# Scores on row tiles and weighing on column tiles in an audio-tower kernel, with small work moved to GpSimd and ScalarE and the lists of all engines rewritten

## The chip, the cores and the metric

One Trainium2 chip, all 8 of its cores, each with 4 of the 32 batches; no core talks to another. The metric is the time of one launch in device microseconds, taken from the slowest core, as the median of several runs.

## The reference

```python
h = tok(x, chan_w, chan_b, conv_w, marker)            # (32, 1024, 48) -> (32, 129, 128)
h = h + attn(layernorm(h), qkv_w, qkv_b, out_w, out_b)
h = h + ffn(layernorm(h), Wg, bg, W1, b1, W2, b2)

# tok: each 8 x 48 patch of the series is embedded by a folded convolution,
#      a position table is added, one marker row is put ahead of the 128 tokens
# attn: 8 heads of 16; rope on each half of a head; full softmax over 129 keys
scores = einsum("bqhd,bkhd->bhqk", q, k) / sqrt(16)
attn = einsum("bhqk,bkhd->bqhd", softmax(scores), v).reshape(b, l, 128) @ out_w.T + out_b
# ffn: 8 experts of 128 -> 128 (gelu) -> 128, all computed; the two best by
#      logits = x @ Wg + bg are mixed with a softmax over the two
```

All of it is float32.

## The kernel before

The kernel is one block with a list of instructions written out by hand for each engine, and semaphores between them. Nothing plans the order: what stands next in an engine's list runs next, once what it waits for has come.

**Stages.** The convolution weights are folded with the channel weights (VectorE, GpSimd and ScalarE each a share) while they arrive by DMA; `embed` (line 1119) makes each batch's tokens `h`. Each batch is normalized, transposed, and projected to q, k, v. Rope is one product of VectorE per projection (`take`, 712): the projection with bias times cos, a second one with swapped weights ("qp", "kp") times sin, and the sum of both. Projections go in three units: batch 0, batch 1, batches 2 and 3 together (`UNITS`, 305). Then comes attention batch by batch, with the experts (`hidden` 1292, `expert_out` 1304) behind it, in two groups of two batches. The four marker rows (one a batch) go a way of their own through attention (`marker_scores` 1237 to `marker_out` 1263) and form a fifth tile `MT` in the second group.

**Heads.** 128 features lie on 128 partitions, 16 to a head, and two neighbouring heads, 32 partitions, are a pair; 4 pairs in all. A score product of one pair `r` (`score`, 1179) has the 128 x 128 block `q_pad[:, b, r, :]` as the stationary operand: q of this pair on its 32 partitions, zeros on the other 96. The moving operand is `k_pair[:, :, b, :]`, 2 x 129 columns, in which the first half has k only on even heads and the second only on odd ones (ScalarE's `pair`, 479). One product so gives both heads' scores, negated, in PSUM bank `r`. `q_pad` is filled with zeros by VectorE at the start (664), and q is written to it pair by pair: pairs 0 and 1 by VectorE (`add_low_queries`, 728), 2 and 3 by GpSimd (`add_high_queries`, 390).

**Softmax.** VectorE's `lows` (735) takes the row minima of a pair's scores, ScalarE's `exps` (487) the exponentials of both heads with their sums; this frees bank `r` for the next batch. TensorE transposes each head's 128 x 128 probabilities (`transpose_probs`, 1191) into bank 4 (pairs 0, 1) or 5 (pairs 2, 3). VectorE's `take_pT` (742) copies a bank, 512 columns, to SBUF; both copies of a batch are VectorE's.

**Weighing.** `weigh(b, r)` (1214) makes two products for one pair. The stationary operand is `v_matrix(b, i)` (248), 128 columns wide, zero but for the 16 columns of head `i`; the moving one is that head's transposed probabilities. All eight of a batch, and a ninth for the marker key (`marker_v`, 1230), add up in one bank. `v_head`, which holds these matrices, is zeroed by GpSimd in two parts (359, 376), the second behind the folding. VectorE makes `marker_v` (`weigh_marker`, 765), takes the reciprocals of the sums (`inverse_sums`, 750) and spreads them to 16 columns a head (`spread_sums`, 757); TensorE transposes these (`transpose_sums`, 1205), ScalarE copies them (`take_recT`, 503), and `norm` (777) multiplies. `project_out` (1232), `add_out` (785), the second normalization (`second_stats` 834, `second_mean`, `second_eps`, GpSimd's `second_root` 441, `second_norm` 790) and `transpose_x2` (1268) lead to the experts.

**Order.** TensorE's list (1387 to 1468) interleaves, pair by pair, transposes of batch b, scores of batch b+1 and weighing of batch b-1; VectorE's is at 942 to 1093, ScalarE's at 552 to 626, GpSimd's at 413 to 457. The part of TensorE's loop:

```python
for b in range(1, NB):
    for r in range(PAIRS):
        transpose_probs(b, r)
        ...
            if b + 1 < NB:
                score(b + 1, r)
            weigh(b - 1, r)
```

## Time and profile before

| | us |
|---|---|
| median of 3 runs (71.8, 71.93, 72.77) | 71.93 |
| the profiled execution | 71.44 |
| span of its slowest core | 69.7 |
| spans of the eight cores | 68.9 to 69.7 |
| TensorE, VectorE, ScalarE, GpSimd busy in that span | 62.7, 52.5, 38.5, 31.8 |

The span runs from the first to the last instruction of a core; the profiled execution's own time has 1.74 us more around it. Times in the trace are us from the start of the span, on core 3, the slowest. PE is TensorE's matmul side, PEld its weight loads, DVE is VectorE, ACT ScalarE, POOL GpSimd. Two records of TensorE stand for one float32 product (two passes), one for a transpose.

### The profile page before, as it was taken

The page shows a single profiled execution, that of the slowest core. Times are in us where ns is not written, and L with a number is a line of the kernel's source. Part 1 is how long each engine was busy: PE and PEld are TensorE (multiplying, and loading weights), DVE is VectorE, ACT ScalarE, POOL GpSimd, SP SyncE. Part 2 cuts the span into 40 slices and gives each one's busy share as a digit, 9 for nine tenths or more (in the row PEclk, how much of TensorE's full clock was granted, in tenths as well). Part 3 has the DMA queues.
Part 4 walks back from the last instruction along what each step waited for, and adds up shares of the span by engine and source line. Part 5 has one row for each costly group of instructions (what it writes and reads, how often), then busy time and mean ns, then how long its engine had stood idle before and what let it go on. Part 6 is the DMA issues. An engine that isn't in the chain of part 4 may idle for free.

```text
span 69.7 us, 1551 instructions; the slowest of 8 cores (68.9 to 69.7 us)
## 1 busy us (share of the span) xinstructions
PE 62.7 (90%) x429; PEld 55.7 (80%) x429; DVE 52.5 (75%) x199; ACT 38.5 (55%) x143; POOL 31.8 (46%) x68
## 2 busy tenths in 40 slices
PE   5993699989997899999999999999999999999910
PEld 2362699977984578999989999999998999999900
DVE  2934698176899997999999896897987489846630
ACT  2543562045253995694978793205675587557620
POOL 6734488985078734389000302002373554523650
PEclk9999956999999999999999999999999999999999
DMA  0898999997200000000000000000000000200002
GB/s 2 172 164 197 274 301 299 335 331 286 78 6 9 0 5 0 0 5 0 0 9 0 0 0 0 0 0 0 0 5 9 0 0 0 75 0 0 0 1 75
DMA packets 3591, 4.59 MB, mean 66 GB/s; under 512 B 504, under 2 KB 3328, under 8 KB 3584
## 3 DMA queue, kind: packets, MB, share of 16 engines
q1 hardware_dynamic: 3576, 4.51, 23.1%
q8 instruction: 3, 0.05, 0.3%
q14 instruction: 4, 0.03, 0.2%
q10 hardware_dynamic: 8, 0.00, 0.0%
HBM read 4.24 MB, written 0.26 MB: 65 GB/s over the span
## 4 chain that ended last, share of the span: by engine, by line
PE 67%; DVE 9%; DMA 8%; issue 4%; POOL 3%; ACT 2%; SPq 2%; POOLq 1%; DVEq 0%; ACTq 0%
PE banks L1227 10%; PE banks L1301 9%; PE banks L1312 8%; PE banks L1115 8%; DMA conv_sb<-convw 8%; PE banks L1189 8%; PE banks L1200 5%; PE banks L1126 3%; PE banks L1168 3%; POOL h L457 2%; DVE q_pad L732 2%; DVE low L738 2%; DVE rope_a L716 2%; ACT side_y L541 2%; DVE rope_b L716 2%
## 5 line engine op out<-in xcount | busy, mean ns | idle before, releaser
L352 POOL TENSOR_TENSOR rstd<-var_eps,power 128x1 f32<-128x1 f32 (+1 forms) x10 | 5.6, 558 | 18.7 <-DVE var_eps L844 14.8
L499 ACT ACTIVATE probs<-banks,low 128x129 f32<-128x129 f32 x32 | 11.4, 382 | 2.6 <-DVE low L738 2.6
L1312 PEld LDWEIGHTS banks<-w_sb,hid 128*128 128x128 f32 x80 | 11.6, 191 | 0.8
L457 POOL TENSOR_TENSOR h<-h,side_y 128x128 f32<-128x128 f32 x18 | 8.2, 455 | 8.5 <-ACT side_y L541 7.8
L1312 PE MATMUL banks<-w_sb,hid 128*128 128x128 f32 x80 | 12.1, 275 | 0.0
L532 ACT ACTIVATE hid<-banks,main_sb 128x256 f32<-128x256 f32 (+1 forms) x16 | 7.6, 476 | 5.7 <-PE banks L1301 5.3
L1301 PE MATMUL banks<-x2T,w_sb 128*128 128x256 f32 (+1 forms) x32 | 9.8, 387 | 0.0
L1189 PE MATMUL banks<-k_pair,q_pad 128*128 128x258 f32 x32 | 9.7, 383 | 0.0
L939 DVE SCALAR_TENSOR_TENSOR h<-banks,gate,h 128x128 f32<-128x128 f32 (+1 forms) x24 | 7.5, 337 | 2.8 <-PE banks L1312 2.4
L1227 PE MATMUL banks<-probsT,v_head 128*128 128x128 f32 x64 | 9.5, 275 | 0.0
L1227 PEld LDWEIGHTS banks<-probsT,v_head 128*128 128x128 f32 x64 | 8.7, 191 | 0.6 <-issue 0.2
L1115 PEld LDWEIGHTS banks<-conv_sb,early_sb 128*128 128x128 f32 x42 | 7.1, 257 | 2.5 <-DMA conv_sb<-convw 2.1
L1115 PE MATMUL banks<-conv_sb,early_sb 128*128 128x128 f32 x42 | 7.4, 350 | 1.7 <-DMA conv_sb<-convw 1.7
L738 DVE TENSOR_REDUCE low<-banks 128x2 f32<-128x258 f32 x16 | 6.6, 420 | 0.7 <-PE banks L1189 0.6
L499 ACT ACTIVATION_READ_ACCUMULATOR probs<-banks,low 128x1 f32 x32 | 7.0, 218 | 0.0
L680 DVE SCALAR_TENSOR_TENSOR weff<-conv_sb,early_sb,weff 128x128 f32<-128x128 f32 x14 | 5.1, 428 | 2.2 <-DMA conv_sb<-convw 2.2
L1200 PE MATMUL banks<-main_sb,probs 128*128 128x128 f32 x32 | 6.2, 274 | 0.0
L541 ACT ACTIVATE side_y<-banks,gate 128x128 f32<-128x128 f32 x16 | 5.8, 364 | 0.3 <-PE banks L1312 0.2
L558 ACT ACTIVATE folded<-conv_sb,early_sb 128x128 f32<-128x128 f32 x8 | 3.2, 400 | 4.5 <-DMA conv_sb<-convw 4.4
L747 DVE COPY probsT<-banks 128x512 f32<-128x512 f32 x8 | 5.4, 681 | 0.0
L1189 PEld LDWEIGHTS banks<-k_pair,q_pad 128*128 128x128 f32 x32 | 4.9, 191 | 0.2 <-issue 0.2
L1103 PE MATMUL banks<-const-bfloat16-1.0 128*128 128x512 bf16 x10 | 4.2, 576 | 0.8 <-PEq L1527 0.8
(142 smaller groups left out, 123.1 us busy)
## 6 DMA issues: line engine op xcount, KB each, us to landing
conv_sb<-convw SPq DMA_DIRECT2D x8, 192.0 KB, 5.5
w_sb<-w SPq DMA_DIRECT2D x2, 512.0 KB, 8.2
x_sb<-xt SPq DMA_DIRECT2D x4, 192.0 KB, 6.9
out<-h SPq DMA_DIRECT2D x2, 128.0 KB
wqkv_sb<-wqkv SPq DMA_DIRECT2D x1, 192.0 KB, 6.9
rope_sb<-rope SPq DMA_DIRECT2D x1, 192.0 KB, 7.4
b_sb<-b2bd SPq DMA_DIRECT2D x1, 192.0 KB, 8.2
main_sb<-main SPq DMA_DIRECT2D x1, 87.5 KB, 6.3
```

The lines of the kernel that those rows point to most:

```text
L457: pool.tensor_tensor(h[:, t, :], h[:, t, :], side_y[:, k % 2, :], ALU.add).then_inc(side_added, 1)
L499: ins = nc.scalar.activation(probs[:, s, i, :], bank(r)[:, e * KEYS:(e + 1) * KEYS], ACT.Exp, bias=low[:, s, i:i + 1], scale=-1.0, accum_o ...
L532: nc.scalar.activation(hid[:, n % HID_BUFS, 0:cols], bank(e % 2)[:, 0:cols], ACT.Gelu, bias=const("b1")[:, e:e + 1]).then_inc(gelu_done, 1)
L541: nc.scalar.activation(side_y[:, k % 2, :], bank(SIDE_BANK[k % 2])[:, 0:HID], ACT.Copy, scale=scale).then_inc(side_taken, 1)
L738: v.tensor_reduce(low[:, b % 2, 2 * r:2 * r + 2], bank(r)[:, 0:2 * KEYS].rearrange("p (e k) -> p e k", e=2), AX.X, ALU.min).then_inc(low_d ...
L939: v.scalar_tensor_tensor(out=h[0:rows, t, :], in0=main_of(n, t, rows), scalar=gate_of(t, e, rows), in1=h[0:rows, t, :], op0=ALU.mult, op1= ...
L1115: mm(bank(4)[:, 0:HID], c.to_broadcast([P, P]), conv_sb[:, d, j, :], start=(j == 0 and d == 0), stop=False)
L1189: mm(bank(r)[:, 0:2 * KEYS], q_pad[:, b, r, :], k_pair[:, :, b, :], start=True, stop=True).then_inc(scored, 1)
L1200: ins = nc.tensor.transpose(bank(4 + n)[:, (at + e) * P:(at + e + 1) * P], probs[:, b % 2, 2 * r + e, 0:TOKENS], ident)
L1227: mm(bank(PV_BANK[b])[:, 0:TOKENS], v_matrix(b, i), probsT[:, s, i, :], start=(i == 0), stop=False)
L1301: mm(bank(e % 2)[:, 0:cols.stop - cols.start], w1_sb[:, e, :], x2T[:, cols], start=True, stop=True).then_inc(hid_ready, 1)
L1312: return mm(dst, hid[:, n % HID_BUFS, i * P:(i + 1) * P], w2_sb[:, e, :], start=True, stop=True)
```

## The change

- q is no longer padded. One addition over 128 partitions writes `q_all` for a whole unit: VectorE for units 0 and 2, GpSimd for unit 1. The zero fill of `q_pad` goes.
- `scores(b, pairs)` makes the scores of two pairs in a row, each a product over the 32 partitions of its pair only: 32 x 128 stationary, 32 x 258 moving. Its waits all stand ahead of the first.
- `v_head` holds 32 columns a head (16 of them zeros). `weigh(b)` makes all eight products of a batch in one go, even heads first: each has a stationary operand of 32 columns and writes 32 partitions of the bank. The marker's product stays whole. GpSimd zeroes `v_head` in one fill (1024 columns in place of 4224), and its other fills move ahead of the folding.
- `weigh_marker` and `spread_sums` move from VectorE to GpSimd.
- For batches 0 to 2 the copy of the second bank of transposed probabilities moves to ScalarE; VectorE keeps both copies of batch 3.
- The lists of all four engines are rewritten around this. ScalarE's copy of the swapped weights comes after two small operations of the marker.

The diff, cut:

```diff
 rope_b = sb("rope_b", [P, 2, NB, TOKENS])
-q_pad = sb("q_pad", [P, NB, PAIRS, TOKENS])
+q_all = sb("q_all", [P, NB, TOKENS])
 k_all = sb("k_all", [P, NB, KEYS])
 k_pair = sb("k_pair", [P, 2, NB, KEYS])
-v_head = sb("v_head", [P, NB * HEADS * HID + P])
+v_head = sb("v_head", [P, NB * HEADS * 2 * HD])
 v_sb = sb("v_sb", [P, NB, HID])
 low = sb("low", [P, 2, HEADS])
...
 def v_matrix(b, i):
-    at = (b * HEADS + i) * HID
-    return v_head[:, at:at + HID]
+    at = (b * HEADS + i) * 2 * HD - HD * (i % 2)
+    return v_head[:, at:at + 2 * HD]
 def v_rows(b):
-    at = b * HEADS * HID
-    return v_head[:, at:at + HEADS * VSTEP].rearrange("p (i c) -> p i c", c=VSTEP)[:, :, 0:HD]
+    at = b * HEADS * 2 * HD
+    return v_head[:, at:at + HEADS * 2 * HD].rearrange("p (i c) -> p i c", c=2 * HD)[:, :, 0:HD]
 def gates(g):
...
     pool.memset(logits[:, :, :], 0.0)
-    half = NB * HEADS * HID // 2
-    pool.memset(v_head[:, 0:half], 0.0)
+    pool.memset(v_head[:, :], 0.0).then_inc(pool_set, 1)
     pool.wait_ge(var_done, 1)
     inverse_root(0, slice(MT, MT + 1), NB, rstd_done)
+    pool.memset(attT_m[:, :], 0.0)
+    pool.memset(gate[:, :, :], 0.0)
+    pool.memset(x2[:, MT, :], 0.0)
+    pool.memset(x2T[:, NB * TOKENS + NB:], 0.0)
+    pool.memset(hid[:, :, GT + NB:], 0.0).then_inc(pads_set, 1)
     for d in range(1, POOL_D):
...
                                cb_folded[:, d, :], ALU.add).then_inc(cb_sum_done, 1)
-    pool.memset(v_head[:, half:], 0.0).then_inc(pool_set, 1)
-    pool.memset(attT_m[:, :], 0.0)
-    pool.memset(gate[:, :, :], 0.0)
-    pool.memset(x2[:, MT, :], 0.0)
-    pool.memset(x2T[:, NB * TOKENS + NB:], 0.0)
-    pool.memset(hid[:, :, GT + NB:], 0.0).then_inc(pads_set, 1)
     def add_keys(u):
...
+    def add_queries(u):
         pool.wait_ge(taken["q"], u + 1)
         pool.wait_ge(taken["qp"], u + 1)
-        pool.tensor_tensor(q_block(r, u), rope_block(rope_a, 0, r, u), rope_block(rope_b, 0, r, u),
-                           ALU.add).then_inc(q_high_done, 1)
-        pool.wait_ge(q_high_done, 2 * u + r - 1)
+        b = slice(*UNITS[u])
+        pool.tensor_tensor(q_all[:, b, :], rope_a[:, 0, b], rope_b[:, 0, b], ALU.add).then_inc(q_done, 1)
+    def weigh_marker(b):
+        s = b % 2
+        if b == 0:
+            pool.wait_ge(setup_taken, 1)
+        if b >= 2:
+            pool.wait_ge(pv_done, b - 1)
+        pool.wait_ge(exp_done, PAIRS * (b + 1))
+        pool.tensor_tensor(marker_v[:, s, :].rearrange("p (i d) -> p i d", d=HD),
+                           vm_rows[:, :].rearrange("p (i d) -> p i d", d=HD),
+                           probs[:, s, :, TOKENS:KEYS].to_broadcast([P, HEADS, HD]),
+                           ALU.mult).then_inc(marker_v_done, 1)
+    def spread_sums(b):
+        s = b % 2
+        pool.wait_ge(inverse_done, b + 1)
+        if b >= 2:
+            pool.wait_ge(recT_ready, b - 1)
+        pool.tensor_copy(rec[:, s, :].rearrange("p (i d) -> p i d", d=HD),
+                         sums[:, s, :].rearrange("p (i a) -> p i a", a=1)
+                         .to_broadcast([P, HEADS, HD])).then_inc(rec_done, 1)
     def add_obias(g):
...
     pool.tensor_scalar(xn[:, 2, :], h[:, 2, :], mean_var[:, 0, 2, 0:1], rstd[:, 0, 2:3],
                        ALU.subtract, ALU.mult).then_inc(xn_done, 1)
-    add_high_queries(0, 2, xn_done, 3)
     first_root(3)
     add_keys(1)
-    add_high_queries(0, 3, k_done, 2)
-    add_high_queries(1, 2, q_high_done, 2)
-    add_high_queries(1, 3, q_high_done, 3)
+    add_queries(1)
     pool.wait_ge(obias_done, 1)
     pool.wait_ge(marker_xn, 1)
     pool.tensor_tensor(h[0:NB, MT, :], h[0:NB, MT, :], obias[0:NB, :], ALU.add).then_inc(m_biased, 1)
     add_keys(2)
-    add_high_queries(2, 2, k_done, NB)
-    add_high_queries(2, 3, q_high_done, 5)
+    weigh_marker(0)
+    spread_sums(0)
     add_obias(0)
     add_obias(1)
     for u in range(len(UNITS)):
         pool.wait_ge(var2_done, n + 1)
         inverse_root(1, slice(t, t + 1), NB if t == MT else P, rstd2_done)
-    for n in range(TILES - 1):
+    weigh_marker(1)
+    spread_sums(1)
+    second_root(0)
+    weigh_marker(2)
+    spread_sums(2)
+    second_root(1)
+    weigh_marker(NB - 1)
+    spread_sums(NB - 1)
+    for n in range(2, TILES - 1):
         second_root(n)
     for k in range(GROUPS * SIDE_STEPS):
         if k == 2:
...
+    def take_pT(b):
+        act.wait_ge(pT_ready[1], b + 1)
+        if b >= 2:
+            act.wait_ge(pv_done, b - 1)
+        nc.scalar.copy(probsT[:, b % 2, PAIRS:].rearrange("p i t -> p (i t)"), bank(5)).then_inc(pT_taken[1], 1)
     def take_recT(b):
         act.wait_ge(recT_ready, b + 1)
...
-        for r in range(PAIRS):
-            if b >= 1 and r == 2:
-                take_recT(b - 1)
-            if b + 1 < NB:
-                exps(b + 1, r)
-            if b == NB - 1 and r == 0:
-                nc.scalar.activation(warm_act[:, :], one, ACT.Gelu)
-            if b == NB and r == 0:
-                take_x2T(0)
-        if b == 0:
+    for b in range(1, NB):
+        exps(b, 0)
+        exps(b, 1)
+        if b > 1:
+            take_recT(b - 2)
+        take_pT(b - 1)
+        exps(b, 2)
+        if b == 1:
             marker_exp()
+        exps(b, 3)
+    nc.scalar.activation(warm_act[:, :], one, ACT.Gelu)
+    take_recT(NB - 2)
+    take_x2T(0)
+    take_recT(NB - 1)
     for e in range(EXPERTS):
         gelu(0, e)
...
     take("q", 0)
     first_eps(2)
     take("qp", 0)
-    add_low_queries(0, 0)
+    add_queries(0)
     embed(3)
-    add_low_queries(0, 1)
     first_stats(3)
     take("k", 1)
     first_mean(3)
+    take("kp", 1)
     first_eps(3)
-    take("kp", 1)
-    lows(0, 0)
     take("q", 1)
     take("qp", 1)
+    lows(0, 0)
+    lows(0, 1)
     first_norm(3)
-    lows(0, 1)
-    add_low_queries(1, 0)
-    add_low_queries(1, 1)
     lows(0, 2)
+    lows(0, 3)
     dve.wait_ge(setup_ready, 2)
     v.tensor_tensor(obias[:, :], bank(OBIAS_BANK)[:, 0:HID], const("ob"), ALU.add).then_inc(obias_done, 1)
     take("k", 2)
     take("kp", 2)
     take("q", 2)
     lows(1, 0)
     lows(1, 1)
-    take_pT(0, 0)
     take("qp", 2)
+    take_pT(0)
+    add_queries(2)
     lows(1, 2)
-    add_low_queries(2, 0)
-    add_low_queries(2, 1)
     lows(1, 3)
-    take_pT(0, 1)
-    inverse_at = inverse_sums(0)
-    weigh_marker(0)
-    spread_sums(0, inverse_at)
+    inverse_sums(0)
     marker_max()
     lows(2, 0)
     lows(2, 1)
-    take_pT(1, 0)
+    take_pT(1)
+    norm(0)
     lows(2, 2)
     lows(2, 3)
-    norm(0)
-    take_pT(1, 1)
-    inverse_at = inverse_sums(1)
-    weigh_marker(1)
-    spread_sums(1, inverse_at)
+    inverse_sums(1)
     inverse_at = marker_inverse()
+    add_out(0)
...
     lows(3, 0)
+    lows(3, 1)
     normed_at = marker_norm(inverse_at)
-    lows(3, 1)
+    stats_at = second_stats(0, P)
     marker_own(normed_at)
-    add_out(0)
-    take_pT(2, 0)
-    stats_at = second_stats(0, P)
+    take_pT(2)
+    mean_at = second_mean(0, P, stats_at)
+    norm(1)
+    second_eps(0, P, mean_at)
     lows(3, 2)
-    mean_at = second_mean(0, P, stats_at)
-    inverse_at = inverse_sums(2)
-    second_eps(0, P, mean_at)
     lows(3, 3)
-    spread_sums(2, inverse_at)
-    norm(1)
-    take_pT(2, 1)
-    weigh_marker(2)
+    inverse_sums(2)
+    add_out(1)
+    stats_at = second_stats(1, P)
     second_norm(0)
-    add_out(1)
+    mean_at = second_mean(1, P, stats_at)
+    take_pT(3)
+    second_eps(1, P, mean_at)
     marker_copy()
-    take_pT(3, 0)
-    stats_at = second_stats(1, P)
-    mean_at = second_mean(1, P, stats_at)
-    second_eps(1, P, mean_at)
+    take_pT(3, 1)
+    norm(2)
+    second_norm(1)
     marker_heads()
-    second_norm(1)
-    norm(2)
-    take_pT(3, 1)
-    inverse_at = inverse_sums(NB - 1)
-    spread_sums(NB - 1, inverse_at)
+    inverse_sums(NB - 1)
     add_out(NB - 2)
-    weigh_marker(NB - 1)
     stats_at = second_stats(NB - 2, P)
+    mean_at = second_mean(NB - 2, P, stats_at)
+    second_eps(NB - 2, P, mean_at)
...
-    def score(b, r):
+    def scores(b, pairs=range(PAIRS)):
         u = min(b, LAST_UNIT)
-        if r == 0:
-            pe.wait_ge(pair_done, 2 * (u + 1))
-        pe.wait_ge(*((q_low_done, 2 * u + r + 1) if r < 2 else (q_high_done, 2 * u + r - 1)))
-        if b == 0:
-            pe.wait_ge(*((taken["q"], 1), (taken["qp"], 1), (taken["v"], 1), (taken["qp"], 2))[r])
-        else:
-            pe.wait_ge(exp_done, PAIRS * (b - 1) + r + 1)
-        mm(bank(r)[:, 0:2 * KEYS], q_pad[:, b, r, :], k_pair[:, :, b, :], start=True, stop=True).then_inc(scored, 1)
+        pe.wait_ge(pair_done, 2 * (u + 1))
+        pe.wait_ge(q_done, u + 1)
+        for r in pairs:
+            if b == 0:
+                pe.wait_ge(*((taken["q"], 1), (taken["qp"], 1), (taken["v"], 1), (taken["qp"], 2))[r])
+            else:
+                pe.wait_ge(exp_done, PAIRS * (b - 1) + r + 1)
+        for r in pairs:
+            c = slice(2 * HD * r, 2 * HD * (r + 1))
+            mm(bank(r)[:, 0:2 * KEYS], q_all[c, b, :], k_pair[c, :, b, :], start=True, stop=True).then_inc(scored, 1)
...
-    def weigh(b, r):
+    def weigh(b):
         s = b % 2
-        pe.wait_ge(pT_taken[r // 2], b + 1)
-        if r == 0:
-            if b == 0:
-                pe.wait_ge(taken["v"], len(UNITS))
-            elif b == 1:
-                pe.wait_ge(attT_done, b)
-            elif b == 2:
-                pe.wait_ge(exp_done, PAIRS * (NB - 1) + PV_BANK[b] + 1)
-        for i in (2 * r, 2 * r + 1):
-            mm(bank(PV_BANK[b])[:, 0:TOKENS], v_matrix(b, i), probsT[:, s, i, :], start=(i == 0), stop=False)
-        if r == PAIRS - 1:
-            pe.wait_ge(marker_v_done, b + 1)
-            mm(bank(PV_BANK[b])[:, 0:TOKENS], marker_v[:, s, :], ident, start=False, stop=True).then_inc(pv_done, 1)
+        for half in range(2):
+            pe.wait_ge(pT_taken[half], b + 1)
+        if b == 0:
+            pe.wait_ge(taken["v"], len(UNITS))
+        elif b == 1:
+            pe.wait_ge(attT_done, b)
+        elif b == 2:
+            pe.wait_ge(exp_done, PAIRS * (NB - 1) + PV_BANK[b] + 1)
+        for e in range(2):
+            for r in range(PAIRS):
+                i, c = 2 * r + e, slice(2 * HD * r, 2 * HD * (r + 1))
+                mm(bank(PV_BANK[b])[c, 0:TOKENS], v_matrix(b, i), probsT[:, s, i, :], start=(e == 0), stop=False)
+        pe.wait_ge(marker_v_done, b + 1)
+        mm(bank(PV_BANK[b])[:, 0:TOKENS], marker_v[:, s, :], ident, start=False, stop=True).then_inc(pv_done, 1)
...
-    score(0, 0)
     project("q", 1)
     project("qp", 1)
-    score(0, 1)
+    scores(0, (0, 1))
     project_v(1)
-    score(0, 2)
+    scores(0, (2, 3))
     transposes(2)
     pe.wait_ge(xnT_taken, 2)
     pe.wait_ge(wo_in, 16)
     pe.wait_ge(bv_done, 1)
     mm(bank(OBIAS_BANK)[:, 0:HID], bv_wide[:, :], wo_sb[:, :], start=True, stop=True).then_inc(setup_ready, 1)
-    score(0, 3)
     for name in ("k", "kp", "q"):
         project(name, 2)
     transpose_probs(0, 0)
-    score(1, 0)
     transpose_probs(0, 1)
-    score(1, 1)
+    scores(1, (0, 1))
     project("qp", 2)
-    score(1, 2)
     project_v(2)
     transpose_probs(0, 2)
-    score(1, 3)
     transpose_probs(0, 3)
...
     for b in range(1, NB):
-        for r in range(PAIRS):
-            transpose_probs(b, r)
-            if b == 1 and r == 0:
-                weigh(0, 0)
-                score(2, 0)
-            else:
-                if b + 1 < NB:
-                    score(b + 1, r)
-                weigh(b - 1, r)
-            if r == 0 and b == 3:
-                project_out(1)
-                marker_transpose()
-            if r == 1 and b == 2:
-                project_out(0)
-            if r == 2:
-                transpose_sums(b - 1)
-                if b == 3:
-                    marker_values()
+        transpose_probs(b, 0)
+        transpose_probs(b, 1)
+        if b >= 2:
+            project_out(b - 2)
+        if b + 1 < NB:
+            scores(b + 1, (0, 1))
+        else:
+            marker_transpose()
+        transpose_sums(b - 1)
+        weigh(b - 1)
+        transpose_probs(b, 2)
+        transpose_probs(b, 3)
+        if b + 1 < NB:
+            scores(b + 1, (2, 3))
+        if b == NB - 1:
+            marker_values()
     transpose_x2(0)
-    weigh(NB - 1, 0)
-    weigh(NB - 1, 1)
     project_out(NB - 2)
     marker_out()
     gate_logits(0)
     hidden(0)
     transpose_sums(NB - 1)
-    weigh(NB - 1, 2)
-    weigh(NB - 1, 3)
+    weigh(NB - 1)
     hidden(1)
```

## Rows read from the trace of the kernel before

**Rows 1.** The page, part 1: busy us, share of the span, instructions.

```profile
PE 62.7 (90%) x429; PEld 55.7 (80%) x429; DVE 52.5 (75%) x199; ACT 38.5 (55%) x143; POOL 31.8 (46%) x68
```

**Rows 2.** The chain of waits, in order of time: start us, us, what.

```profile
24.65 1.13 PE banks L1168 x4
...
29.28 0.89 PE banks L1243 x8
...
30.39 0.45 PE banks L1227 x4
30.84 0.44 PE banks L1189 x2
31.28 0.22 PE banks L1200 x2
...
42.62 0.81 PE banks L1260 x8
...
48.08 0.43 PE banks L1301 x2
```

**Rows 3.** Window: length; PE, PEld, DVE, ACT, POOL busy (instructions); granted clock; DMA.

```profile
24.65:49.63 24.98, 24.98 (x189) 23.57 (x190) 22.25 (x86) 15.70 (x73) 7.06 (x15) 1.00 0.00 1
```

**Rows 4.** The same chain, at the first stall of the experts.

```profile
51.79 0.56 POOL rstd L352
```

**Rows 5.** Groups by line, window 24.65 to 49.63: busy us, mean ns, idle before.

```profile
L1227 PE MATMUL banks<-probsT,v_head 128*128 128x128 f32 x64 | 9.5, 275 | 0.0
...
L1189 PE MATMUL banks<-k_pair,q_pad 128*128 128x258 f32 x24 | 7.2, 381 | 0.0
...
L747 DVE COPY probsT<-banks 128x512 f32<-128x512 f32 x8 | 5.4, 681 | 0.0
...
L761 DVE COPY rec<-sums 128x128 f32<-128x128 f32 x4 | 1.4, 352 | 0.0
...
L732 DVE TENSOR_TENSOR q_pad<-rope_a,rope_b 32x256 f32<-32x256 f32 x2 | 1.2, 620 | 0.0
...
L772 DVE TENSOR_TENSOR marker_v<-vm_rows,probs 128x128 f32<-128x128 f32 x4 | 1.1, 284 | 0.0
```

**Rows 6.** Timeline of TensorE around line 1134: weight loads, then matmuls.

```profile
14.14 0.53 PEld L1126 LDWEIGHTS banks<-weff,x_sb 128*128 128x128 f32 x4
14.79 0.13 PEld L1134 LDWEIGHTS banks<-main_sb,xn 4*128 4x128 f32 x1
...
14.03 0.83 PE L1126 MATMUL banks<-weff,x_sb 128*128 128x128 f32 x6
14.79 0.22 PE L1134 MATMUL banks<-main_sb,xn 4*128 4x4 f32 x1
```

**Rows 7.** Timeline of VectorE at 31.5 us.

```profile
31.54 0.75 DVE L761 COPY rec<-sums 128x128 f32<-128x128 f32 x1
```

**Rows 8.** ScalarE: timeline of exps, then copies by line over the whole span.

```profile
33.06 0.36 ACT L499 ACTIVATE probs<-banks,low 128x129 f32<-128x129 f32 x1
...
33.75 0.37 ACT L499 ACTIVATE probs<-banks,low 128x129 f32<-128x129 f32 x1
...
36.71 0.37 ACT L499 ACTIVATE probs<-banks,low 128x129 f32<-128x129 f32 x1 [0.58 <-DVE low L738]
...
L507 ACT COPY recT<-banks 128x128 f32<-128x128 f32 x4 | 1.1, 269 | 2.7 <-PE banks L1212 2.7
...
L470 ACT COPY xnT<-banks 128x256 f32<-128x256 f32 x1 | 0.4, 372 | 0.0
```

**Rows 9.** Groups of GpSimd by line and shape over the whole span.

```profile
L457 POOL TENSOR_TENSOR h<-h,side_y 128x128 f32<-128x128 f32 x18 | 8.2, 455 | 8.5 <-ACT side_y L541 7.8
...
L439 POOL COPY v_sb<-v_head 128x128 f32<-128x128 f32 x4 | 1.0, 288 | 0.0
```

**Rows 10.** Two windows early in the span, columns as in rows 3.

```profile
5.80:7.50 1.70, 0.00 (x0) 0.00 (x0) 0.28 (x1) 0.00 (x0) 0.61 (x2) 1.00 0.93 221
8.50:9.50 1.00, 1.00 (x7) 1.00 (x6) 1.00 (x4) 0.51 (x2) 0.87 (x2) 0.50 1.06 328
```

52 lines of the change are left out of this document (11 added, 41 removed).

## The prediction

> **What bounds the kernel now.** I began with the page's busy shares [rows 1]: TensorE is busy for 90% of the span, VectorE 75%, ScalarE 55%, GpSimd 46%. The chain of waits then says where that counts. Up to 24.6 us it runs through DMA, TensorE and VectorE in turn, VectorE last. From 24.65 to 49.63 us every piece of it is TensorE's, each following the one before with no gap [rows 2]. The window over that stretch [rows 3] puts numbers beside it: 24.98 us long, TensorE 24.98 busy, VectorE 22.25, ScalarE 15.70, GpSimd 7.06, clock 1.00. So all of the attention from batch 1 on is a TensorE list with VectorE 11% behind it, and that is the stretch which the change rewrites. Behind it come the experts, which the change leaves alone; their first stall ends with a GpSimd root for a last tile of attention and the normalization behind it [rows 4], so that they start and stall by when attention hands over. What attention gains or loses is passed on.
>
> **What an operation costs TensorE.** A busy time overstates it, since ends are modelled; the chain gives the rate [rows 2]. A product is two passes. A score (258 columns) takes 0.44 us, 0.22 a pass; two weighing products take 0.45, 0.11 a pass; two transposes of one pass take 0.22. In the stage stand 24 score passes and 64 weighing passes [rows 5]: 24 x 0.22 = 5.3 us and 64 x 0.11 = 7.1 us, half of the stage. A result can be read some 0.16 us after its slot (380 ns recorded for a 0.22 slot).
>
> **The tiles.** Scores go from four products over 128 partitions to four over 32 partitions each, weighing from eight outputs over 128 columns to eight of 32. No row shows two products in the array together. One bound is no overlap: nothing saved. The other is full overlap of what is issued together (two scores, four weighings): scores halve, -2.6 us, weighing falls to a quarter, -5.3 us, together -7.9. I take a value between, because both passes of a product want the same tile and the list has them in a row: A1 A2 B1 B2. If starts keep the order of the list, A2 waits for A1 and only B1 can go beside A2. Two scores then take 3 slots in place of 4 (0.65 for 0.87 us, six pairs in the stage: -1.3), and eight weighings 9 slots in place of 16 (1.0 for 1.78 us, four batches: -3.1). Together -4.4 us.
>
> The Trainium skill ("TensorE: Matmul & The Clock Gate", Part 3, What overlaps and what doesn't) says that matmuls start and end strictly in program order, and that products on different tiles run side by side. No row here has two tiles; its table (3.07 times for four row tiles) would make a batch's weighing 1.78/3.07 = 0.58 us, an estimate near the lower end.
>
> **The edges.** Tiles alternate with whole-array work: two score groups and one weighing a batch, ten groups in the stage (six and four), each entered and left, so 20 edges. The trace has one such entry, the 4-row transpose of line 1134 [rows 6]. Weight loads before it start 0.11 us apart (14.14 to 14.48), its own 0.31 after the last; its matmul starts 0.20 after the one before (14.59, by the cadence) in place of 0.11. So an entry costs 0.1 to 0.2 us there; leaving is hidden by a ScalarE wait. Bounds are 0 (the gap was its semaphore waits) and 0.2; I take 0.1, as the matmul start gives: +2.0 us, and +4.0 at the far end.
>
> The Trainium skill ("TensorEngine Tiling (Array Packing)", Key Properties) says that changing the tiling mode drains TensorE. The row above agrees in sign; by a drain at the row's weight-load figure, 20 edges cost 4.0 us and nearly eat the -4.4.
>
> TensorE's own sum is thus -4.4 + 2.0 = -2.4 us, between -7.9 and +4.0.
>
> **The other engines.** Per batch VectorE gives up a copy of 512 columns (0.68, three of the four batches), the marker's product (0.28) and the spread of the sums (0.35, one of them 0.75 beside a GpSimd addition [rows 7]); and two 32-row query additions of unit 2 (0.62 each) become one over 128 rows, the same 0.62, since rows lie side by side. That is -2.0 - 1.1 - 1.4 - 0.6 = -5.1, leaving 17.1 [rows 5, 7]. ScalarE gains three copies of 512 columns: 0.27 for 128 and 0.37 for 256 [rows 8] make about 0.58, so +1.7, 17.4 in all. GpSimd gains four products at 0.45 (bound above 0.75, the stretched copy of rows 7) and four copies at 0.29 [rows 9], and loses high-half additions; it stays under half busy, and a spread starts as soon as the reciprocal is there. Its queue does hold things up in one place: the spread of batch 0 waits for a reciprocal that VectorE reaches at about 29.9, with the obias additions and the marker's value copies queued behind, wanted only from 35 us on. The last marker product stands behind the root of batch 1 and ends 1 us ahead of its use. Bound for all of it: 0 to +0.5; I take 0.
>
> **Before the stage.** VectorE's fill of the padded q is gone, but its next work waits for DMA in any case: 0. The fills moved on GpSimd end before the first folded product: 0. Of VectorE's four 32-row additions for units 0 and 1, one 128-row addition stays (three fewer), but unit 1's q and qp products now come ahead of the first minima, so that ScalarE's first exps start where they did, and the copy of xnT behind them too. The swapped-weights copy moves behind two ScalarE operations that wait for TensorE: it still ends ahead of the first projection that wants it. I take 0 here, bounds -0.6 and +0.3.
>
> **The walk through the stage.** Sums alone would let three engines run at once; what they allow is set by who waits. I lay the new lists beside each other with the prices above: scores of two 0.85 with edges, weighing 1.3 to 1.4 with edges and the marker's product, four transposes 0.44, exps of one pair 0.69 (33.06 to 33.75 [rows 8]), minima of one pair 0.4.
> Batch 1: projections and the first transposes to 25.75, scores to 26.6, qp and v to 27.5, transposes, second scores to 28.8, marker scores (0.89) to 29.7, where the old list ended at 30.17. ScalarE starts batch 1's exps at 28.1, with the copy 0.58 and the marker's exp in their middle, and ends at 31.75.
> Batch 2: scores 30.2 to 30.9; sums' transpose 31.4 (it waits for the marker's exp); weighing to 32.8; transposes, second scores to 34.0. ScalarE's first exps start at 31.75 in place of 33.06, but the second half waits: norm(0) follows the weighing and the recT copy, minima of the third pair follow norm(0), exps at 34.4. They end at 35.8, hardly ahead of the old end at 36.13 (36.71 less 0.58 idle [rows 8]).
> Batch 3: TensorE transposes and projects out to 34.8, scores to 35.5; ScalarE starts at 35.9 (before 36.71); weighing to 37.1, second scores to 38.3; exps end at 39.9.
> Tail: weighing of batch 2 to 41.3, last transposes 41.7, marker values (0.22 + 0.81) to 42.75. VectorE copies the last probabilities to 42.55, norm(2) and second norm to 43.2; then TensorE transposes x2, projects, logits, first hidden layer to 45.0, weighs batch 3 to 46.5 and starts the second hidden layer there, 1.6 us ahead of 48.08 [rows 2]. With full overlap and free edges the same walk has ScalarE bound (3.6 a batch) and reaches that point at 44.9, 3.2 ahead. With staircase and edges of 0.17 it is 46.8 to 47, 1.2 ahead.
> I take 2.0 us saved, nearer to the first of the two, since the array has one entry row and no overlap row.
>
> **Sum.** The profiled execution took 71.44 us (span 69.7, 1.74 around it). 71.44 - 2.0 = 69.4. The median of the three runs is 71.93, 0.49 above it; the forecast in the metric is 71.93 - 2.0 = 69.9 us. Its own range, by walks of 1.2 and 3.2: 68.7 to 70.7.
>
> **The rivals.**
> 1. All waits move aside and the sums rule. TensorE falls by 7.9 to 17.1, VectorE stands at 17.1, ScalarE at 17.4; at VectorE's present fill of the stage (22.25/24.98 = 0.89) that is 19.6 us, 5 less: 66.9. For it: the old lists already run at that fill. Against: in the walk norm stands ahead of minima on VectorE, and a copy between exps on ScalarE.
> 2. The gain is eaten by bundling: a norm waits for the whole weighing of a batch, and minima and exps behind it. ScalarE idled 0.58 us for minima once in the old stage [rows 8]; at 0.6 more in each of three batches, less 1.8 of the 2.0: 71.7. Against: in the walk ScalarE has spare time in batch 3.
> 3. Slower: the tiles don't overlap and each edge costs. TensorE then has its old sum plus 20 edges of 0.1 to 0.2, +2 to +4, with nothing to place beside them: 71.9 + 3 = 74.9. It decides once the saving of the tiles is under 2 us. For it: the entry row. Against: it needs both at once.
> 4. The clock. After 1.7 us without matmuls (5.80 to 7.50) the granted clock was 0.50 from 8.50 to 9.50 [rows 10], the 1.2 GHz level. A TensorE that now waits in attention could fall so again; 3 us at half speed cost 1.5: 71.4 and, twice, 72.9. Against: in the walk no wait is longer than 0.6 us.
>
> **How the numbers follow.** A gain of 2% is 1.44 us, about what a measurement of this kernel can tell from no change. Forecast 0.50 (0.42 faster, 0.08 within); rival 1, 0.14, faster; rival 2, 0.18 (0.14 within, 0.04 slower); rival 3, 0.13, slower; rival 4, 0.05 (0.02 within, 0.03 slower). Faster 0.56, within 0.24, slower 0.20. The range holds the forecast, rival 2 and 4, and the near parts of 1 and 3: 67.3 to 73.2.
>
> **What would show it.** Right: two scores start within 0.3 us and take 0.6 to 0.7 from first start to next whole-array start less edges; eight weighings take about 1.0 us; the first whole-array load after a group starts some 0.1 late; TensorE is idle 1 to 3 us in the stage with ScalarE and VectorE near 17 us each; second hidden layer at 46 to 46.5. Wrong: eight weighings near 1.8 us (rival 3), or near 0.5; loads 0.2 late or more; ScalarE idle over 1 us a batch for minima (rival 2); granted clock under 1.00 between 24 and 48 us (rival 4).

## The result and the profile after

The changed kernel took 68.53 us (median of four runs, 68.4 to 69.23), the kernel before 72.3 us on the same chip (four runs, 71.8 to 72.77). The ratio is 0.9505, with a 95% interval of 0.9402 to 0.9609: faster by 5%. The forecast was 69.9, 2.0 us less than the 71.93 of the kernel before; measured are 3.8 us less. The profiled execution took 68.4 us, with a span of 66.6 us on its slowest core, core 3; the other cores have 64.7 to 66.1.

The page of the kernel after, busy time by engine and the granted clock in 40 slices of the span, answers to [rows 1]. The digits of the PEclk line are tenths of full speed:

```profile
PE 59.3 (89%) x429; PEld 47.0 (71%) x429; DVE 44.7 (67%) x183; ACT 39.4 (59%) x146; POOL 28.7 (43%) x70
...
PEclk9999999999999856999999999999999999999999
```

TensorE has the same 429 records and 3.4 us less busy time, VectorE 7.8 us less. The clock line has a dent that I come back to: core 3 is the slowest core because of it.

**Where the time went.** Cores start their first embedding product at 11.8 to 13.4 us in either profile, by when their data come, so spans compare badly. Lengths between marks compare to 0.1 us. I use three marks: the last embedding product, the one VectorE addition of `obias` (the output bias, soon after the first scores), and the first product of the first hidden layer. The last stretch runs to the last first-layer product (columns of these rows: count, shortest/median/longest ns, first and last start). On core 2 of the kernel after:

```profile
L1107 PE MATMUL banks<-weff,x_sb x24: 274/275/363, 11.8 to 17.6; 128*128 128x128 f32 x24
...
L976 DVE TENSOR_TENSOR obias<-banks,rope_sb x1: 292/292/292, 21.9 to 21.9; 128x128 f32<-128x128 f32 x1
...
L1286 PE MATMUL banks<-x2T,w_sb x32: 378/383/463, 41.5 to 59.4; 128*128 128x256 f32 x16, 128*128 128x260 f32 x16
```

and on core 2 of the kernel before:

```profile
L1126 PE MATMUL banks<-weff,x_sb x24: 275/275/275, 12.6 to 18.3; 128*128 128x128 f32 x24
...
L979 DVE TENSOR_TENSOR obias<-banks,rope_sb x1: 292/292/292, 23.6 to 23.6; 128x128 f32<-128x128 f32 x1
...
L1301 PE MATMUL banks<-x2T,w_sb x32: 379/382/462, 45.4 to 63.7; 128*128 128x256 f32 x16, 128*128 128x260 f32 x16
```

| stretch | before | after | |
|---|---|---|---|
| last embedding product to `obias` (early) | 5.2 to 5.3 | 4.2 to 4.3 | -1.0 |
| `obias` to first hidden layer (attention) | 21.8 to 21.9 | 19.6 to 19.7 | -2.2 |
| first hidden layer, first to last (experts) | 18.3 | 17.9 to 18.0 | -0.35 |

All cores fall in these bands, but for core 3 after, with 21.3 in attention. Together it is 3.55 us, beside 3.8 between the medians. (Some executions of any of these kernels are a few per cent slower on a part of the cores; a median below is over all executions of a kernel, a ratio is without those.) Windows over attention, core 2 after, then core 2 before (columns as in [rows 3]):

```profile
21.90:41.50 19.60, 18.13 (x159) 13.41 (x159) 14.59 (x51) 16.65 (x77) 7.32 (x19) 1.00 0.01 2
```

```profile
23.60:45.40 21.80, 21.52 (x165) 20.28 (x164) 19.53 (x62) 14.69 (x69) 6.30 (x13) 1.00 0.01 2
```

Before, TensorE filled the stretch. After, it stands idle for 1.5 us of it, VectorE has lost 4.9 us and ScalarE gained 2.0.

**The tiles.** TensorE's timeline on core 2 of the kernel after shows the new prices (start, us, line, partitions and shape, number of passes). The list from the scores at 31.06 to those at 34.83:

```profile
31.06 0.70 PE L1173 MATMUL banks<-k_pair,q_all 32*128 32x258 f32 x4
31.70 0.66 PE L1184 MATMUL banks<-main_sb,probs 128*128 128x128 f32 x4
32.19 0.39 PE L1220 MATMUL banks<-wo_sb,attT 128*128 128x128 f32 x2
32.50 0.70 PE L1173 MATMUL banks<-k_pair,q_all 32*128 32x258 f32 x4
33.14 0.33 PE L1196 MATMUL banks<-main_sb,rec 128*128 128x128 f32 x1
33.40 0.64 PE L1213 MATMUL banks<-probsT,v_head 128*32 128x128 f32 x16
33.97 0.49 PE L1215 MATMUL banks<-main_sb,marker_v 128*128 128x128 f32 x2
34.30 0.60 PE L1184 MATMUL banks<-main_sb,probs 128*128 128x128 f32 x4
34.83 0.70 PE L1173 MATMUL banks<-k_pair,q_all 32*128 32x258 f32 x4
35.46 0.65 PE L1184 MATMUL banks<-main_sb,probs 128*128 128x128 f32 x4
```

Its weight loads in the same stretch (a bracket gives the idle time ahead and what ended it):

```profile
33.40 0.38 PEld L1213 LDWEIGHTS banks<-probsT,v_head 128*32 128x32 f32 x16
33.97 0.30 PEld L1215 LDWEIGHTS banks<-main_sb,marker_v 128*128 128x128 f32 x2 [0.20 <-issue]
...
34.83 0.30 PEld L1173 LDWEIGHTS banks<-k_pair,q_all 32*128 32x128 f32 x4 [0.17 <-issue]
```

Read starts, not ends. Sixteen weighing passes take 0.57 us from the first to the start of the next product, where they took 1.78. All sixteen loads are out in 0.38 us, 0.024 apart, so the second pass of a product did not hold back the other tiles: each column tile has four passes of 0.11, and the group takes 0.44 and a tail. Two scores take 0.63 where they took 0.87: half of 0.87 and a tail of 0.19.

The tails are one part of the exits: the first whole-array load behind weighing comes after a gap of 0.20, and the matmul behind a group comes 0.13 to 0.19 late. The other part stands behind them. The marker's product, first behind weighing, takes 0.33 to the next start (33.97 to 34.30) for its two passes of 0.11, and four transposes behind scores 0.49 (31.70 to 32.19) for 0.44. So an exit is about 0.24 in all. An entry is 0.1: four transposes between the marker's product and scores take 0.53 in place of 0.44, and the projection ahead of scores 0.31 (32.19 to 32.50) in place of 0.22. A sum over the rows agrees. From 31.06 to 34.83 the list takes 3.77 us; the same passes by the chain's rates, with the tiles overlapped and the edges free, are 2.75. That leaves 1.02 us for three groups, 0.34 for each.

The Trainium skill ("TensorE: Matmul & The Clock Gate", Part 3, Measured speedup vs the span model) gives 3.07 times for four row tiles, from which the prediction had an estimate of 0.58 us a batch for weighing. The trace agrees in the number, at 0.57, but its parts are others: four column tiles overlap fully, 0.44 for 1.78, and 0.13 of it is the exit. The Trainium skill ("TensorEngine Tiling (Array Packing)", Key Properties) says that a change of the tiling mode drains TensorE. The trace agrees here too, with 0.20 us idle ahead of the whole-array load behind weighing, and it puts the price at 0.34 us for a group's two edges.

### The profile page after: what moved, and what is told of

Same layout as the page of the kernel before. It is cut to its first block, busy times and chain, and to the rows that moved or that the text cites. A ratio compares the mean times of both kernels' runs of the same rounds, so it can differ in the third digit from the quotient of the medians.

```text
span 66.6 us, 1528 instructions; the slowest of 8 cores (64.7 to 66.6 us)
## 1 busy us (share of the span) xinstructions
PE 59.3 (89%) x429; PEld 47.0 (71%) x429; DVE 44.7 (67%) x183; ACT 39.4 (59%) x146; POOL 28.7 (43%) x70
## 4 chain that ended last, share of the span: by engine, by line
PE 54%; ACT 12%; DVE 8%; issue 8%; DMA 8%; POOL 3%; SPq 2%; POOLq 1%; DVEq 0%; ACTq 0%
PE banks L1297 11%; PE banks L1286 11%; DMA conv_sb<-convw 8%; ACT probs L513 7%; PE banks L1096 7%; PE banks L1149 6%; PE banks L1107 4%; PE banks L1184 2%; PE banks L1273 2%; PE banks L1213 2%; DVE rope_a L736 2%; PE banks L1355 2%; DVE rope_b L736 2%; POOL h L471 1%; PE banks L1262 1%
## 5 line engine op out<-in xcount | busy, mean ns | idle before, releaser
L757 DVE TENSOR_REDUCE low<-banks 128x2 f32<-128x258 f32 x16 | 6.0, 418 | 2.1 <-PE banks L1173 2.0
L1096 PEld LDWEIGHTS banks<-conv_sb,early_sb 128*128 128x128 f32 x42 | 5.5, 203 | 2.6 <-DMA conv_sb<-convw 1.4
L1096 PE MATMUL banks<-conv_sb,early_sb 128*128 128x128 f32 x42 | 6.3, 300 | 1.0 <-DMA conv_sb<-convw 1.0
L1173 PE MATMUL banks<-k_pair,q_all 32*128 32x258 f32 x32 | 5.7, 431 | 0.0
L1184 PE MATMUL banks<-main_sb,probs 128*128 128x128 f32 x32 | 5.4, 294 | 0.0
L1286 PEld LDWEIGHTS banks<-x2T,w_sb 128*128 128x128 f32 x32 | 4.9, 192 | 0.0
L1184 PEld LDWEIGHTS banks<-main_sb,probs 128*128 128x128 f32 x32 | 4.1, 152 | 1.0 <-ACT probs L513 0.7
L405 POOL COPY rec<-sums 128x128 f32<-128x128 f32 x4 | 1.2, 291 | 7.0 <-DVE sums L774 7.0
L1149 PE MATMUL banks<-xnT,wqkv_sb 128*128 128x128 f32 (+1 forms) x12 | 3.7, 395 | 0.3 <-ACT xnT L484 0.3
```

The source lines that it names most:

```text
L757: v.tensor_reduce(low[:, b % 2, 2 * r:2 * r + 2], bank(r)[:, 0:2 * KEYS].rearrange("p (e k) -> p e k", e=2), AX.X, ALU.min).then_inc(low_d ...
L1096: mm(bank(4)[:, 0:HID], c.to_broadcast([P, P]), conv_sb[:, d, j, :], start=(j == 0 and d == 0), stop=False)
L1149: mm(bank(PROJ_BANK[u][name])[:, 0:unit_size(u) * TOKENS], weights(name), xnT[:, unit_cols(u)], start=True, stop=True).then_inc(ready[name ...
L1173: mm(bank(r)[:, 0:2 * KEYS], q_all[c, b, :], k_pair[c, :, b, :], start=True, stop=True).then_inc(scored, 1)
L1184: ins = nc.tensor.transpose(bank(4 + n)[:, (at + e) * P:(at + e + 1) * P], probs[:, b % 2, 2 * r + e, 0:TOKENS], ident)
L1286: mm(bank(e % 2)[:, 0:cols.stop - cols.start], w1_sb[:, e, :], x2T[:, cols], start=True, stop=True).then_inc(hid_ready, 1)
```

## The experiments

Each kernel is the changed one with one edit, but for old_lists_tiles, which is the kernel before with one. Lengths are the three stretches of the table, on cores whose clock was 1.00 in attention; after has 4.2 / 19.6 / 18.0. The kernels ran in three groups on three chips, and beside them the kernel before took 71.57 us (the first four kernels below), 73.13 (the next four) and 71.92 (the last four). So times compare by their ratio to before, where one was taken, and small differences by the lengths alone.

**Which tiles pay.** weigh_whole gives weighing its 128-column stationary operands back:

```diff
-v_head = sb("v_head", [P, NB * HEADS * 2 * HD])
+v_head = sb("v_head", [P, NB * HEADS * HID + P])
-for e in range(2):
-    for r in range(PAIRS):
-        i, c = 2 * r + e, slice(2 * HD * r, 2 * HD * (r + 1))
-        mm(bank(PV_BANK[b])[c, 0:TOKENS], v_matrix(b, i), probsT[:, s, i, :], start=(e == 0), stop=False)
+for i in range(HEADS):
+    mm(bank(PV_BANK[b])[:, 0:TOKENS], v_matrix(b, i), probsT[:, s, i, :], start=(i == 0), stop=False)
```

> The kernel after, with weighing back on the whole array (128-column matrices, eight products in one go) and nothing else changed. The trace after has eight weighings with their exit in 0.58 us where the old ones took 1.78, so TensorE gets 1.2 us more a batch, 4.8 in all, less 0.2 an edge. Theory 1 (the tiles pay only where TensorE is on the path, that is in the tail, batches 2 and 3): 1.5 to 2.3 us slower than after, 70.0 to 70.9. Theory 2 (TensorE still bounds every batch): 3.5 to 4.5 us slower, 72.0 to 73.0, and TensorE gapless in the stage. Theory 3 (the gain comes from the lists and the moved work alone): under 0.7 us slower.

72.87 us (71.77 to 74.08), ratio to before 1.0073 [0.9943, 1.0204]; stretches 4.3 / 22.5 / 19.0. The whole gain in time is gone, 2.9 us in attention and 1.0 in the experts, where the last batch's weighing stands. That is the size of the second theory and not its picture: TensorE still has 1.2 us of gaps in attention (21.2 busy of 22.4 on core 2). The early stretch did not move, so the bigger zero fills that came back with it cost nothing. The chain of waits on core 1 of weigh_whole has TensorE's weighing in it again at the price of [rows 2] for 16 passes:

```profile
34.49 1.79 PE banks L1215 x16
...
39.21 1.80 PE banks L1215 x16
```

scores_whole makes scores over 128 partitions; both_whole has both edits. A score over all partitions adds up four pairs, so its values are not a head's own, at the price of the old product:

```diff
-mm(bank(r)[:, 0:2 * KEYS], q_all[c, b, :], k_pair[c, :, b, :], start=True, stop=True).then_inc(scored, 1)
+mm(bank(r)[:, 0:2 * KEYS], q_all[:, b, :], k_pair[:, :, b, :], start=True, stop=True).then_inc(scored, 1)
```

> The kernel after, with each score product over all 128 partitions (it then sums the scores of all pairs, so the values are others; time as for a padded q). In the trace after, two scores on row tiles take 0.63 us from first start to the next start, with 0.17 us before the first load; two whole ones take 0.87. Theory 1 (edges eat the row tiles): within 0.5 us of after. Theory 2 (row tiles pay by full overlap): 0.44 a group, 1.5 to 2.6 us slower.

69.16 us (67.86 to 74.83), ratio 0.9479 [0.9373, 0.9585]; 4.3 / 19.6 / 18.0, the lengths of after within 0.1. This is the first theory. Beside column tiles, row tiles are worth nothing that shows: with their edges two scores save about 0.1 us (0.44 overlapped, 0.34 of edges and 0.1 left of 0.87), and TensorE has 1.5 us to wait in the stretch anyway.

> The kernel after with no tiles at all: weighing and scores both on the whole array, the rewritten lists and the moved work kept (scores sum over all pairs, as above). If lists and moved work alone gave half of the gain: 70.3 or so. If, without tiles, bundling costs as much as the moved work gives: 71.5 to 72.5, level with before. If bundles without tiles hurt: above 73.

72.59 us (71.85 to 73.33), ratio 1.0058 [0.9942, 1.0174]; 4.3 / 22.8 / 19.0. Where TensorE is short again, row tiles are worth 0.3 us (22.8 against weigh_whole's 22.5). The window over attention, core 2 of both_whole:

```profile
22.50:45.30 22.80, 21.88 (x158) 19.93 (x159) 15.57 (x50) 16.97 (x77) 7.38 (x19) 1.00 0.01 1
```

VectorE has 4.0 us less in it than before, and the stretch is 1.0 us longer: without tiles the moved work and the new lists bring nothing in attention by themselves. By the lengths both_whole is 0.7 us behind before (-1.0 early, +1.0, +0.7 in the experts), and the time of a launch has it level, as the middle one of the expectations had it.

**Tiles in the old lists.** old_lists_tiles is the kernel before with tiled operands where they stood, interleaved pair by pair:

```diff
-mm(bank(r)[:, 0:2 * KEYS], q_pad[:, b, r, :], k_pair[:, :, b, :], start=True, stop=True).then_inc(scored, 1)
+mm(bank(r)[:, 0:2 * KEYS], q_pad[c, b, r, :], k_pair[c, :, b, :], start=True, stop=True).then_inc(scored, 1)
-    mm(bank(PV_BANK[b])[:, 0:TOKENS], v_matrix(b, i), probsT[:, s, i, :], start=(i == 0), stop=False)
+    mm(bank(PV_BANK[b])[c, 0:TOKENS], v_matrix(b, i)[:, c], probsT[:, s, i, :], start=(i % 2 == 0), stop=False)
```

> The kernel before with the two tile forms alone: each score over its 32 partitions, each weighing on 32 columns, one pair at a time between transposes as before, padded q and all lists kept. Here every single score and every two weighings have edges of their own: 16 score groups and 16 weighing groups, of which 28 lie in the stage. At 0.2 us to enter and 0.2 to leave, 28 x 0.4 = 11 us of edges against 3.8 us saved in weighing: several us slower than before, 75 to 80. At 0.1 an edge: 28 x 0.2 = 5.6 against up to 5.3: about level with before. If edges cost nothing (rival): 3 to 4 us faster, 68 to 69, and the rewritten lists are worth nothing.

79.05 us (77.35 to 84.96); 5.2 / 28.0 / 18.1. Attention is 6.2 us longer than before. TensorE's timeline, core 2 of old_lists_tiles:

```profile
31.06 0.62 PE L1229 MATMUL banks<-probsT,v_head 128*32 128x128 f32 x4
31.61 0.70 PE L1190 MATMUL banks<-k_pair,q_pad 32*128 32x258 f32 x2
32.24 0.44 PE L1201 MATMUL banks<-main_sb,probs 128*128 128x128 f32 x2
32.61 0.70 PE L1190 MATMUL banks<-k_pair,q_pad 32*128 32x258 f32 x2
```

One pair's weighing, 4 passes in a single tile, takes 0.55 to the next start (31.06 to 31.61), hardly less than 16 passes over four tiles (0.57). One score takes 0.63, as long as two. Two transposes take 0.37 in place of 0.22. Nothing overlaps, as a group holds one tile only, and every pair pays for its edges: 1.55 us for 1.11. This is the price of rival 3, and the rewritten lists are what avoids it. The time is in the expected 75 to 80, but its sum was another: it had 11 us of edges less 3.8 saved by weighing, where the trace has 0.44 a pair, 6.2 in all, and nothing saved.

**The small moves.** spare_adds puts the 32-row additions back on VectorE that the unpadded q saves early on, three in all, writing to a buffer that nobody reads:

```diff
     add_queries(0)
     embed(3)
+    spare_add(1)
...
     first_norm(3)
+    spare_add(2)
+    spare_add(3)
     lows(0, 2)
```

> The kernel after, plus three additions of 32 x 128 on VectorE into a tile that nobody reads, where the old list had its low-query additions of units 0 and 1. In the traces obias starts 6.32 us behind the first rope product before and 5.31 after, on the slowest cores. Theory 1 (that 1.0 us is the additions): from first embedding to obias 1.0 to 1.1 us longer, time 0.7 to 1.1 us more. Theory 2 (it is the order, since ScalarE's first exps gate it, as my prediction had it): under 0.2 us.

70.07 us (69.94 to 70.21), ratio 0.9658 [0.9501, 0.9815]; 5.1 / 19.2 / 18.0. VectorE's timeline, core 2 of spare_adds:

```profile
20.18 0.30 DVE L758 TENSOR_TENSOR spare<-rope_a,rope_b 32x128 f32<-32x128 f32 x1
...
22.91 0.57 DVE L758 TENSOR_TENSOR spare<-rope_a,rope_b 32x128 f32<-32x128 f32 x2
```

The three additions cost 0.87 us of VectorE and the early stretch grows by 0.9: VectorE is the path there, as the first theory had it, and 0.9 of the -1.0 of the table are these additions. Attention gives 0.4 of it back, so they are worth 0.5 in all.

copies_vector returns ScalarE's three copies of transposed probabilities to VectorE; sums_vector returns the marker value and the spread sums from GpSimd to VectorE:

```diff
-        take_pT(b - 1)            # ScalarE
+    take_pT(0, 1)                 # VectorE, behind lows(1, 3)
+    take_pT(1, 1)                 # behind lows(2, 3)
+    take_pT(2, 1)                 # behind lows(3, 3)
```

> The kernel after, with both copies of the transposed probabilities on VectorE for all batches; ScalarE's three are gone. In the trace after, ScalarE's exps and copies are the chain from 28.2 to 33.4 us. Theory 1 (ScalarE bounds batches 1 and 2): sharing costs as much as it gives, within 0.5 us of after, perhaps faster. Theory 2 (VectorE needed the relief): 1 to 2 us slower.

69.93 us (69.49 to 70.19), ratio 0.9657 [0.9488, 0.9826]; 4.2 / 20.5 / 17.9: the copies on ScalarE are worth 0.9 us, between the two theories.

```diff
-    weigh_marker(b)               # GpSimd, all four batches
-    spread_sums(b)
+    inverse_sums(b)               # VectorE
+    weigh_marker(b)
+    spread_sums(b)
```

> The kernel after, with the marker product and the spread of the sums back on VectorE, each behind the reciprocal. VectorE gets 0.28 + 0.25 us a batch and some drain. Theory 1 (VectorE is not on the path except in the tail): 0 to 0.5 us slower; it may even win where GpSimd's list holds the marker product of batch 2 behind a root (2.9 us of the chain after, 34.93 to 37.76). Theory 2 (the move is a main part of the gain): over 1 us slower.

69.91 us (69.77 to 70.35); 4.2 / 19.7 / 18.2. The move of 1.8 us (four times 0.24 and 0.22) from VectorE to GpSimd is worth 0.1 in attention and 0.2 to 0.3 in the experts, as the first theory had it.

marker_tiles makes the marker's product on four column tiles, so that it belongs to the weighing group:

```diff
-mm(bank(PV_BANK[b])[:, 0:TOKENS], marker_v[:, s, :], ident, start=False, stop=True).then_inc(pv_done, 1)
+for r in range(PAIRS):
+    c = slice(2 * HD * r, 2 * HD * (r + 1))
+    ins = mm(bank(PV_BANK[b])[c, 0:TOKENS], marker_v[:, s, c], ident, start=False, stop=True)
+ins.then_inc(pv_done, 1)
```

> The kernel after, with the marker's product on four column tiles (32 columns of marker_v each) in place of one whole product, in the same group as the weighing. In the trace after, a group of 16 passes takes 0.58 us with its exit and the whole marker product 0.22 more; passes in a group start 0.025 us apart. Eight more passes would cost 0.2: level with 0.22, so TensorE gains nothing by count; but the result is out earlier only if the exit drain (0.2) came ahead of the marker before. Theory: norm starts 0.1 to 0.3 us earlier in batch 3, time 0 to 0.4 us less.

69.35 us (68.76 to 69.55); 4.2 / 19.5 / 18.0. At most 0.1 us in attention, the low end of what was expected, and less than the time of a launch can resolve.

**What bounds attention now.** Two kernels take work away: exps_half takes the exponentials of batches 2 and 3 over 64 keys in place of 129, so that its softmax leaves keys out, and lows_half takes the minima of batches 2 and 3 over 64 keys, which only shifts the exponents by another number.

```diff
-    ins = nc.scalar.activation(probs[:, s, i, :], bank(r)[:, e * KEYS:(e + 1) * KEYS], ACT.Exp,
+    n = KEYS if b < 2 else KEYS // 2
+    ins = nc.scalar.activation(probs[:, s, i, 0:n], bank(r)[:, e * KEYS:e * KEYS + n], ACT.Exp,
```

> The kernel after, with the exponentials of batches 2 and 3 over the first 64 keys only (the other columns keep older values, the sums leave them out). A copy of 128 columns takes 0.27 us and of 256 0.37, so 65 columns fewer are 0.05 us an exp, 16 of them 0.8 us of ScalarE. Theory 1 (ScalarE is what bounds batches 2 and 3 now): from obias to the first hidden layer, 19.6 us after on an undisturbed core, 0.6 to 0.8 less. Theory 2 (the ring norm, minima, exps, with waits on both sides, bounds them): 0.1 to 0.4 less. Theory 3 (TensorE): none.

68.21 us in one run; 4.2 / 19.4 / 18.0. ScalarE has 0.8 us less to do (16 exponentials at 0.05), and attention gains 0.2. The timeline of ScalarE, core 4 of exps_half, has exponentials waiting longer than the same ones of after did (0.27 and 0.33 on its core 4):

```profile
32.53 0.31 ACT L514 ACTIVATE probs<-banks,low 128x64 f32<-128x64 f32 x1 [0.47 <-DVE low L758]
...
36.29 0.31 ACT L514 ACTIVATE probs<-banks,low 128x64 f32<-128x64 f32 x1 [0.39 <-DVE low L758]
```

```diff
-    bank(r)[:, 0:2 * KEYS].rearrange("p (e k) -> p e k", e=2), AX.X,
+    bank(r)[:, 0:2 * KEYS].rearrange("p (e k) -> p e k", e=2)[:, :, 0:KEYS // 2 if b >= 2 else KEYS], AX.X,
```

> The kernel after, with the row minima of batches 2 and 3 over the first 64 keys of each head (the exponents are then shifted by another number). A reduction of 258 columns takes 0.42 us, its part by the column some 0.27, so half of the columns is 0.13 us less for each of 8. Theory 1 (ScalarE bounds): 0.2 us or less from obias to the first hidden layer. Theory 2 (the ring): the reduction of the first and of the third pair of each batch lies in it, 4 x 0.13 = 0.5 us less.

69.05 us in one run; 4.2 / 19.5 / 18.0: 0.1, with 0.8 us less of VectorE in the stretch. Neither engine by itself is the bound. The ring of the expectations (norm, minima, exponentials) is not shown either: exps_half has the 0.1 to 0.4 expected of it, lows_half not the 0.5. The chain of waits, core 2 of after, goes over three engines (start, us, what):

```profile
29.26 2.10 ACT probs L513 x12
31.36 0.16 ACT recT L527
...
31.61 0.27 DVE attT L782
...
32.15 0.41 DVE low L757
...
32.74 0.29 POOL rec L405
33.03 2.83 issue
...
35.90 0.07 POOL rstd L344
...
36.42 0.42 POOL marker_v L395
36.83 0.24 POOL rec L405
...
37.12 0.33 PE banks L1196
```

ScalarE copies the spread reciprocals (recT) only behind its exponentials, VectorE's norm (attT) waits for that copy, minima stand behind the norm, and exponentials wait for minima. Lower in the chain is a second place, on GpSimd: the marker values and the sums of batch 2 stand behind the root of batch 0 (35.90), which GpSimd awaited for 2.87 us, and TensorE stood 0.67 us for them at 37.12. VectorE's list feeds both. Its reciprocal of these sums stands behind the last minima and starts at 36.40, so that the spread could not have come much before; how much of the 0.67 is the root's was not tried.

minima_first (built on marker_tiles) takes the norm off the minima's way:

```diff
-norm(0)
-lows(2, 2)
+lows(2, 2)
+norm(0)
 lows(2, 3)
...
-norm(1)
-second_eps(0, P, mean_at)
-lows(3, 2)
+lows(3, 2)
+norm(1)
+second_eps(0, P, mean_at)
```

> The kernel with the marker's product on column tiles, and in VectorE's list the minima of the third pair ahead of norm in batches 2 and 3. In the trace after, ScalarE idles 0.27 us at 34.17 and 0.33 at 38.08 for these minima, which stand behind a norm that waits for ScalarE's own copy. Theory 1 (that ring is a bound): 0.4 to 0.6 us less from obias to the first hidden layer than the 19.5 with marker tiles, time 0.3 to 0.6 less. Theory 2 (the tail takes it back, as the last copy of probabilities and norm(2) wait for TensorE): under 0.2.

69.63 us (69.18 to 70.5), ratio 0.9746 [0.9663, 0.9829]; 4.2 / 20.3 / 18.0: 0.8 us longer in attention than marker_tiles. No theory had this. The timelines of core 2 show why, first marker_tiles, then minima_first. Their `obias` starts at 24.77 and 22.39, and what counts is the distance from it:

```profile
34.51 0.29 DVE L782 TENSOR_TENSOR attT<-banks,recT 128x128 f32<-128x128 f32 x1 [1.15 <-ACT recT L527]
34.71 0.75 DVE L757 TENSOR_REDUCE low<-banks 128x2 f32<-128x258 f32 x2
...
35.35 0.70 PE L1173 MATMUL banks<-k_pair,q_all 32*128 32x258 f32 x4
...
38.76 0.55 POOL L344 TENSOR_TENSOR rstd<-var_eps,power 128x1 f32<-128x1 f32 x1 [2.83 <-DVE var_eps L843]
...
39.98 0.33 PE L1196 MATMUL banks<-main_sb,rec 128*128 128x128 f32 x1 [0.71 <-POOL rec L405]
```

```profile
32.26 0.43 DVE L757 TENSOR_REDUCE low<-banks 128x2 f32<-128x258 f32 x1 [1.28 <-PE banks L1173]
32.60 0.28 DVE L782 TENSOR_TENSOR attT<-banks,recT 128x128 f32<-128x128 f32 x1
...
33.36 0.70 PE L1173 MATMUL banks<-k_pair,q_all 32*128 32x258 f32 x4
...
37.14 0.55 POOL L344 TENSOR_TENSOR rstd<-var_eps,power 128x1 f32<-128x1 f32 x1 [3.46 <-DVE var_eps L843]
...
38.36 0.33 PE L1196 MATMUL banks<-main_sb,rec 128*128 128x128 f32 x1 [0.71 <-ACT probs L513]
```

The minima of the third pair come only 0.07 us earlier (9.94 to 9.87 behind `obias`), since even ahead of the norm they wait for TensorE's scores: in batch 2 the norm had held them up by no more than that. The norm comes 0.47 later (9.74 to 10.21). TensorE's list has the projection of its result (L1223) ahead of the next batch's scores (L1173), so these come 0.39 later (10.58 to 10.97). That is half of the loss. The other half comes in batch 3, by way of GpSimd: VectorE's `second_eps` stands behind the norm, GpSimd's root waits for it and comes 0.76 later (13.99 to 14.75), the spread of the sums stands behind the root, and its transpose on TensorE comes 0.76 later too (15.21 to 15.97), 0.39 of it from the first half. The profile names ScalarE for this last wait; in the program it is for the spread, which ends at 38.30.

weigh_early (on minima_first) weighs the last batch ahead of the second half of the experts' preparation:

```diff
+    weigh(NB - 1)
     transpose_x2(0)
...
     hidden(0)
     transpose_sums(NB - 1)
-    weigh(NB - 1)
     hidden(1)
```

> As minima_first, and TensorE weighs batch 3 behind the marker values, ahead of the second normalization's transposes, where it idled 0.3 us for VectorE, and not between the first two hidden layers. The first hidden layer comes 0.3 to 0.6 us later, the stretch from it to the last one gets 0.6 to 0.8 shorter. Theory 1: sum 0.2 to 0.4 us less than minima_first. Theory 2 (VectorE's list, in which norm(3) stands behind the places, sets the gates and with them the experts): no change.

69.89 us (68.91 to 70.86), ratio 0.9741 [0.9671, 0.9811]; 4.2 / 20.8 / 17.7. It moves 0.5 us into attention and takes 0.3 out of the experts, 0.2 more in sum, which neither theory had. No version tried that computes the full result beats the changed kernel by more than 0.1 us in the stretches.

## Why the prediction came out as it did

The time fell in the range, 0.2 us below the forecast's own range and 1.4 us below the forecast, against which the kernel before was also 0.4 us higher in the end (72.3 for 71.93). The gain was nearly twice the 2.0 forecast. That the stage itself gained about what was said is in part luck. The parts:

- **The tiles** were mis-sized, and the reason given for it fell. The sign of wrong named for it came, with weighing near 0.5. I had taken the two passes of a product to hold back the products behind them. The tiles overlap fully: weighing 0.44 us a batch before its exit where the staircase had 1.0, scores 0.44 where it had 0.65. This is the far bound, -7.9 in place of -4.4. That two scores took 0.63, as the staircase's 0.65 had it, is a coincidence: 0.19 of it is the exit.
- **The edges** were too cheap. I had 0.1 for each of 20. Entering costs that, leaving 0.24, so 10 groups cost 10 x 0.34 = 3.4 us for my 2.0; the load behind a group is 0.2 late, another of the signs of wrong. TensorE's own sum is then -4.5, not -2.4. weigh_whole has the net of both for weighing: 1.0 us a batch, which is 1.34 less 0.34.
- **The attention stretch** gained 2.2 us, close to the 2.0 taken, by two misses that largely cancel: TensorE got nearly twice the relief, and waits ate more of it. The walk had been right in kind: it had 1.2 with the staircase and edges of 0.17, and 3.2 with full overlap and free edges, and the kernel, with full overlap and edges of 0.17 on average, lies between. VectorE's -4.9 in the windows answers to -5.1, ScalarE's +2.0 to +1.7. The waits I named are there, the minima's at half of rival 2's price (0.27 and 0.34 for 0.6), but in batch 2 they are waits for TensorE's scores, not for the norm, as minima_first shows. GpSimd's term was taken as 0: TensorE waits 0.67 us for it once, of which the root's own part is open.
- **Before the stage** I took 0 with a bound of -0.6. It measured -1.0. The argument ("ScalarE's first exps start where they did") looked at one consumer; the path to the second scores and the next projections runs through VectorE's queue, and three additions fewer shorten it by 0.9, as spare_adds shows. 0.5 of it reaches the end. With these 0.5 us back the time would have been 69.0, inside the forecast's own range.
- **The experts** were to pass the gain on and gave 0.35 more. The stall of [rows 4] is gone: from 40.11 us to the last first-layer product after's chain is TensorE throughout, and on core 2 the time that TensorE loses there fell from 0.27 to 0.06. With the sums and marker values back on VectorE (sums_vector) it is 0.29. The rest, 0.13, is weighing: here stood half a batch of it on the whole array, now it is a whole batch in tiles, and that is still shorter.
- **Rival 1** (the sums rule) did not come: VectorE is busy for 14.59 of 19.60 us, 0.74, not 0.89. Its condition that waits move aside is what exps_half and lows_half deny, as less work on either engine hardly shortens the stretch. **Rival 2** has waits of the kind it named, at half of the size, and not for the reason it gave in batch 2, as above.
- **Rival 3** did not come, as the tiles do overlap; its edges are a real price, 6.2 us in old_lists_tiles, and the change keeps it down by grouping. **Rival 4** (the clock) came true on one core, next.

## What to carry over

Group tiled products: in this kernel a group among whole-array work cost 0.34 us for its two edges. Sixteen passes on four tiles earned 1.34 us against it, two scores on two tiles 0.44, and a group on one tile nothing. Where a kernel's list has no gaps, ask what an item waits for before you move it ahead, and follow what stands behind it in every in-order list that its result passes, also of the engine that got faster. Count removed work ahead of the stage by the queue it leaves, not by its first consumer alone.

## What was unexpected of the hardware

The clock fell inside attention. Windows of core 3 of the kernel after (the last three columns are the granted clock, DMA share and GB/s):

```profile
22.00:23.00 1.00, 0.67 (x3) 0.54 (x3) 0.33 (x2) 1.00 (x6) 0.44 (x1) 0.82 0.00 0
23.00:24.00 1.00, 1.00 (x3) 0.76 (x3) 0.48 (x1) 1.00 (x6) 0.00 (x0) 0.50 0.02 8
...
25.00:26.00 1.00, 1.00 (x7) 0.67 (x5) 0.48 (x1) 0.19 (x1) 1.00 (x3) 0.50 0.00 0
```

TensorE waited here for ScalarE's copy of the normalized tokens, was 0.67 busy, and then ran at 0.50, the 1.2 GHz level, up to 26 us, and back at 2.4 GHz after. The core's attention took 21.3 us in place of 19.6, and this made it the slowest core. The same loss of some 1.6 us shows on one core of copies_vector (22.1 for 20.5), sums_vector (21.4 for 19.7) and exps_half (21.0 for 19.4), and in old_lists_tiles on three, one of them with 35.8 us at a mean clock of 0.78. In the profile of before no core fell below 1.00 in this stretch.

The wait does not explain the fall by itself. The other cores of after have the same wait and did not fall. Core 3 of before was less busy just ahead of the stretch and did not fall, and core 3 of old_lists_tiles fell with TensorE recorded busy throughout:

```profile
22.00:23.00 1.00, 0.37 (x3) 0.17 (x2) 1.00 (x5) 0.96 (x6) 0.92 (x3) 1.00 0.00 0
```

```profile
22.00:23.00 1.00, 1.00 (x7) 0.69 (x6) 0.97 (x3) 0.77 (x4) 0.77 (x2) 1.00 0.00 0
...
24.00:25.00 1.00, 1.00 (x4) 0.82 (x4) 0.65 (x2) 1.00 (x8) 0.41 (x1) 0.50 0.03 8
```

No experiment forced the fall, so its cause stays open. The metric takes the slowest core: the profile of after might have ended as much as 0.5 us earlier without it (66.6 against 66.1 for the next core).

An exit and an entry have their price even when the tiled group is a single product: a score over 32 partitions took 0.63 us (old_lists_tiles) where the same score over 128 partitions, three quarters of them zeros, took 0.44 in the kernel before.
